# adaLN layer with head-mixing attention and a mixture of experts: LayerNorm modulation moved from the normed rows into the key weights and rank-one terms

### What is the reference?

```
mod = silu(c) @ wmod                      # per sequence: sa, ca, ga, sb, cb, gb, each of 1024 channels
h = layernorm(x) * (1 + ca) + sa
q, k, v = h @ Wq, h @ Wk, h @ Wv          # 16 heads of 64
energy[a, b] = sum over rows s, d of q[a, s, d] * k[b, s, d]     # 16 x 16 per sequence
attention = softmax(energy / 8)           # over b
x = x + ga' * (concat_heads(attention @ v) @ Wo + bo)
h = layernorm(x) * (1 + cb) + sb
x = x + gb' * top-2-of-8 mixture of experts(h)
```

### Which lines change?

The kernel now stores only the normed rows z, with no scale or shift, and takes the Gram matrix of z. With c = 1 + ca and s = sa, h = z diag(c) + 1 s^T, so that h^T h = diag(c) (z^T z) diag(c) + rank-one terms of u = the column sums of z and of s. The key weights are multiplied by c by channel (key_weights), the eviction of G Wk by c again, and the rest enters as one-row matmuls (urow, prow) in gk and in energy_rows. u comes from a VectorE sum over each transposed tile (tile_sums); the transposed tiles, which the value product reads, are modulated by channel later (modulate). ScalarE does the norming pass (normed1); an x buffer is given back only behind it, and a tile's factors are computed behind the next tile's statistics. The two first wmod blocks, Wk and Wq are now converting loads put on GpSimd's DMA queue at the start, with no wait; scale and shift are made by channel (two groups of 64 two-column matmuls) between the Gram stage of sequence 0 and the tiles of sequence 1. The row of ga is made much later, that of gb behind 14 of the 16 value blocks. gk of sequence 0 is packed two to a tile into the last 8 tiles of sequence 1.

The diff, cut to its core (buffers, semaphores and unchanged neighbours left out):

```diff
-        def mod_first():
-            def part(j, n, k, ps):
+        def mod_first(j):
+            W, ps = ((WM3, psG), (WM7, psC[:, 512:1024]))[j]
+            t.wait_ge(d_wm[j], 16)
+            for c in range(NCHUNK):
+                for k in range(NCHUNK):
+                    m = t.matmul(ps[:, 2 * c:2 * c + 2], W[:, k, 128 * c:128 * c + 128],
+                                 csil[:, k, :], start=(k == 0), stop=(k == NCHUNK - 1))
+            m.then_inc(t_md, 1)
...
+        def k_rows(n):
+            t.wait_ge(v_sm, 5 * n + 5)
+            if n == 0:
+                t.wait_ge(d_wk, 16)
+            t.wait_ge(s_r, 6 * n + 2)
+            for k in range(NCHUNK):
                 for h in range(2):
-                    m = t.matmul(halves(ps)[h],
-                                 csil[:, k, n:n + 1].to_broadcast([128, 128]),
-                                 WMB[j][:, k, 512 * h:512 * h + 512],
+                    m = t.matmul(psR[n][h], scw[:, k, 32:65], halves(WK[:, k, :])[h],
                                  start=(k == 0), stop=(k == NCHUNK - 1))
-                if k == NCHUNK - 1:
-                    m.then_inc(t_md, 1)
-            t.wait_ge(s_sil, 1)
+            m.then_inc(t_r, 1)
...
             for j in range(NCHUNK):
-                t.matmul(ps, G[:, j, 128 * i:128 * i + 128], halves(WK[:, j, :])[h],
+                t.matmul(ps, G[:, j, 128 * i:128 * i + 128], halves(AK[n][:, j, :])[h],
                          start=(j == 0), stop=False)
-            t.matmul(ps, idS[:], halves(WK[:, i, :])[h], start=False, stop=True).then_inc(t_t, 1)
+            t.matmul(ps, idS[:], halves(AK[n][:, i, :])[h], start=False, stop=False)
+            t.matmul(ps, urow[n][0:1, 128 * i:128 * i + 128], halves(prow[n][0:1, :])[h],
+                     start=False, stop=True).then_inc(t_t, 1)
...
+        def energy_rows(n):
+            for b in range(NCHUNK):
+                m = t.matmul(psG[:, 0:128], urow[n][32:33, 128 * b:128 * b + 128],
+                             prow[n][32:33, 128 * b:128 * b + 128],
+                             start=False, stop=(b == NCHUNK - 1))
             m.then_inc(t_e, 1)
...
-        mod_first()
+        t.wait_ge(s_sil, 1)
         for i in range(NT):
             turn(i)
             gram_first(i)
-            if i == ROW2_AT:
-                mod_row(2)
         for c in range(4):
             gram_rest(0, c)
+        t.wait_ge(s_g, GE)
+        mod_first(1)
+        mod_first(0)
         for w in range(NT):
             turn(NT + w)
-            if w % 2 == 0 and w // 2 < NCHUNK - 1:
-                gram_turn(0, w // 2)
-            gk(0, w)
-            if w:
-                energy(0, w - 1)
+            if w < NCHUNK - 1:
+                gram_turn(0, w)
+            if w in ROWS_AT:
+                (u_row, k_rows, q_row)[ROWS_AT.index(w)](0)
+            a = 2 * (w - G_K)
+            if a >= 0:
+                gk(0, a)
+            if a >= 1:
+                energy(0, a - 1)
             gram_first(NT + w)
+            if a >= 0:
+                gk(0, a + 1)
+                energy(0, a)
         energy(0, NT - 1)
+        energy_rows(0)
         for c in range(4):
             gram_rest(1, c)
-            if c == 1:
+            if c == 0:
+                u_row(1)
+            elif c == 1:
                 mid_sel(0)
+                k_rows(1)
+            elif c == 2:
+                q_row(1)
...
+        energy_rows(1)
+        mod_row(2)
         mod_row(4)
         gate_shift()
...
                 mid_att(1)
-            if v == 4:
-                mod_row(5)
             if 5 <= v < 13:
                 fold(1, v - 5)
+            if v == 13:
+                mod_row(5)
...
+        def tile_sums(i):
+            n, u = divmod(i, NT)
+            v.wait_ge(s_T, i + 1)
+            if n and u == 0:
+                v.wait_ge(v_sm, 1)
+            v.reduce_sum(usum[:, :, u:u + 1],
+                         H1T[n][u // 8][:, :, 128 * (u % 8):128 * (u % 8) + 128],
+                         axis=AX.X).then_inc(v_u, 1)
+        def sums(n):
+            b = 5 * n
+            v.wait_ge(v_u, NT * (n + 1))
+            v.wait_ge(v_cs, 2)
+            if n == 0:
+                v.wait_ge(v_one, 4)
+            else:
+                v.wait_ge(t_r, 3)
+            v.reduce_sum(ucol, usum, axis=AX.X).then_inc(v_sm, 1)
+            v.wait_ge(v_sm, b + 1)
+            v.tensor_copy(ucolb, ucol).then_inc(v_sm, 1)
+            v.tensor_tensor(wcol, ucol, ccol[:, :, n], ALU.mult).then_inc(v_sm, 1)
+            v.tensor_copy(scw[:, :, 32], scol[:, :, n]).then_inc(v_sm, 1)
+            v.wait_ge(v_sm, b + 3)
+            v.scalar_tensor_tensor(scw[:, :, 64], scol[:, :, n], float(SEQ), wcol,
+                                   ALU.mult, ALU.add).then_inc(v_sm, 1)
+        def key_weights(n):
+            if n == 0:
+                v.wait_ge(d_wk, 16)
+            else:
+                v.wait_ge(t_r, 5)
             for k in range(NCHUNK):
-                v.wait_ge(d_wm[1][k], 16)
-                v.tensor_copy(WMB[1][:, k, :], WM[:, 1, k, :]).then_inc(v_wc, 1)
-            v.wait_ge(t_md, 3)
-            v.tensor_scalar_add(ca1rep[0], psC, 1.0).then_inc(v_rep, 1)
-            v.wait_ge(t_md, 4)
-            v.tensor_scalar_add(ca1rep[1], psA, 1.0).then_inc(v_rep, 1)
+                v.tensor_scalar(AK[n][:, k, :], WK[:, k, :], ccol[:, k, n:n + 1], None,
+                                ALU.mult).then_inc(v_a, 1)
+        def modulate(n, h, k):
+            if h == 0 and k == 0:
+                v.wait_ge(s_T, NT * (n + 1))
+                v.wait_ge(v_u, NT * (n + 1))
+            a = H1T[n][h][:, k, :]
+            v.tensor_scalar(a, a, ccol[:, k, n:n + 1], scol[:, k, n:n + 1],
...
-        def ln_norm(i):
-            n, u = divmod(i, NT)
-            b = LN * i
-            x, c = xb[i % 3], lnst[i % 3]
-            if i == 0:
-                v.wait_ge(v_rep, 1)
-            v.scalar_tensor_tensor(t1, x, c[:, 12:13], ca1rep[n],
-                                   ALU.subtract, ALU.mult).then_inc(v_ln, 1)
+        def ln_factors(i):
+            c = lnst[i % 3]
             v.wait_ge(s_ln, i + 1)
-            v.reciprocal(c[:, 15:16], c[:, 14:15]).then_inc(v_ln, 1)
-            v.wait_ge(v_ln, b + 6)
-            if u == 0:
-                v.wait_ge(s_rep, n + 1)
-            if i == 8:
-                v.wait_ge(d_z, 64)
-            if n:
-                v.wait_ge(t_gb, u + 1)
-            v.scalar_tensor_tensor(HR[:, u, :], t1, c[:, 15:16], sarep[n],
-                                   ALU.mult, ALU.add).then_inc(v_ln, 2)
+            v.reciprocal(c[:, 15:16], c[:, 14:15]).then_inc(v_f, 1)
+            v.wait_ge(v_f, 2 * i + 1)
+            v.tensor_scalar(c[:, 13:14], c[:, 12:13], c[:, 15:16], -1.0,
...
-        ln_stats(0)
-        mod_first()
         for i in range(NU):
+            ln_stats(i)
             if i:
-                ln_stats(i)
-            ln_norm(i)
-            if i == ROW2_AT + 1:
-                mod_row(2)
+                ln_factors(i - 1)
+            if i >= 3:
+                tile_sums(i - 3)
+            if i == NT + 2:
+                by_channel()
+                sums(0)
+            if i == NT + 7:
+                key_weights(0)
+        ln_factors(NU - 1)
+        for i in range(NU - 3, NU):
+            tile_sums(i)
+        sums(1)
         energies(0)
         block_diagonal(0)
+        key_weights(1)
         mod_row(3)
         for k in range(8):
             folded(0, k)
+            modulate(0, k // 4, 2 * (k % 4))
+            modulate(0, k // 4, 2 * (k % 4) + 1)
+        mod_row(2)
         mod_row(4)
         gates()
         energies(1)
         block_diagonal(1)
-        mod_row(5)
         for k in range(8):
             folded(1, k)
+            modulate(1, k // 4, 2 * (k % 4))
+            modulate(1, k // 4, 2 * (k % 4) + 1)
+        mod_row(5)
         for n in range(N_SEQ):
             gate_weights(n)
...
+        def normed1(i):
+            n, u = divmod(i, NT)
+            c = lnst[i % 3]
+            s.wait_ge(v_f, 2 * (i + 1))
+            if i == 8:
+                s.wait_ge(d_z, 64)
+            if n:
+                s.wait_ge(t_gb, u + 1)
+            s.activation(HR[:, u, :], xb[i % 3], AF.Identity, bias=c[:, 13:14],
+                         scale=c[:, 15:16]).then_inc(s_hr, 1)
+        def rows_out(n, j):
+            to, p = ((urow[n], slice(0, 1)), (prow[n], slice(0, 33)),
+                     (urow[n], slice(32, 33)))[j]
+            s.wait_ge(t_r, 3 * n + j + 1)
+            for h in range(2):
+                s.activation(halves(to)[h][p, :], psR[n][h][p, :], AF.Copy).then_inc(s_r, 1)
...
+            elif n:
+                s.wait_ge(t_e, NE)
             s.activation(tsb[w % 2], halves(psC)[1] if n == 0 else halves(psC)[w % 2],
-                         AF.Copy).then_inc(s_t, 1)
+                         AF.Copy, scale=ccol[:, i, n:n + 1]).then_inc(s_t, 1)
...
```

(160 more changed lines are left out.)

101 lines of the change are left out of this document (32 added, 69 removed).

### What did one profiled run look like?

How to read it: one execution, slowest core, us unless ns; L and a number is a source line. 1 busy time by engine, 2 the same in 40 slices (tenths; PEclk the granted TensorE clock), 3 DMA queues, 4 the chain that set the end, 5 groups by cost and what they waited for, 6 DMA issues and landing times.

```text
span 1062.8 us, 16635 instructions; the slowest of 8 cores (1049.4 to 1062.8 us)
## 1 busy us (share of the span) xinstructions
PE 869.1 (82%) x5168; PEld 424.6 (40%) x5264; DVE 442.8 (42%) x763; ACT 471.2 (44%) x998; POOL 218.8 (21%) x182
## 2 busy tenths in 40 slices
PE   3535478898999898899767845798999998999994
PEld 0112244455544443444335413443444443444441
DVE  1458877931214633433676434632222222222221
ACT  3112124442344544556422324264665665665562
POOL 0200000000000000000000201233555555455552
PEclk9767789999999999999888876799999999999997
DMA  9899722366483299654899792456998989898888
GB/s 268 183 233 216 150 93 88 113 110 91 78 136 64 28 213 229 213 179 160 181 233 237 187 267 44 78 98 125 188 161 157 169 158 185 165 167 159 155 166 129
DMA packets 58697, 166.14 MB, mean 156 GB/s; under 512 B 7660, under 2 KB 7660, under 8 KB 58616
## 3 DMA queue, kind: packets, MB, share of 16 engines
q0 software_dynamic: 35536, 95.01, 53.2%
q1 hardware_dynamic: 23080, 70.06, 20.3%
HBM read 131.06 MB, written 67.64 MB: 187 GB/s over the span
## 4 chain that ended last, share of the span: by engine, by line
DMA 42%; PE 31%; issue 11%; DVE 9%; ACT 3%; SPq 2%; POOL 1%; DVEq 0%; POOLq 0%; ACTq 0%; another core or an unknown queue 0%
DMA out<-ysb,idx 26%; DMA xo<-x 8%; PE psC L514 5%; PE psA L579 3%; DMA out<-xo 3%; PE psA L596 3%; PE psB L596 2%; DMA WM<-wmod 2%; PE psA L447 2%; DVE lnst L937 2%; PE psB L579 2%; DMA xb<-x 2%; DVE lnst L843 2%; PE psA L692 2%; SPq L1460 1%
## 5 line engine op out<-in xcount | busy, mean ns | idle before, releaser
L1365 POOL DMA_INDIRECT out<-ysb,idx x78 | 123.2, 1579 | 227.9 <-DMA out<-ysb,idx 127.0
L1330 ACT ACTIVATE hgT<-psC,shift,scale 128x128 bf16<-128x128 bf16 x312 | 113.3, 469 | 89.1 <-PE psC L672 89.1
L692 PE MATMUL psA<-EXP,hgT 128*128 x622 | 147.1, 391 | 4.6 <-issue 4.3
L1330 ACT ACTIVATE hgT<-psT,shift,scale 128x128 bf16<-128x128 bf16 x312 | 113.3, 468 | 82.3 <-PE psT L672 82.3
L692 PE MATMUL psB<-EXP,hgT 128*128 x586 | 136.4, 385 | 3.4 <-issue 1.5
L1127 DVE SCALAR_TENSOR_TENSOR ysb<-psA,wsl,gb 128x1024 f32<-128x1024 f32 x39 | 50.0, 1283 | 140.8 <-PE psA L697 133.0
L1127 DVE SCALAR_TENSOR_TENSOR ysb<-psB,wsl,gb 128x1024 f32<-128x1024 f32 x39 | 50.1, 1284 | 134.0 <-PE psB L697 120.7
L692 PEld LDWEIGHTS psA<-EXP,hgT 128*128 128x128 bf16 x624 | 61.4, 101 | 74.1 <-issue 13.2
L692 PEld LDWEIGHTS psB<-EXP,hgT 128*128 128x128 bf16 x624 | 60.5, 99 | 68.3 <-issue 5.7
L1351 POOL DMA_INDIRECT hg<-h2scr,idx x78 | 77.3, 991 | 23.8 <-issue 22.2
L1337 POOL DMA_DIRECT2D EXP<-expw x8 | 7.0, 884 | 294.7 <-remote 144.7
(11 more groups left out here) (228 smaller groups left out, 1277.3 us busy)
## 6 DMA issues: line engine op xcount, KB each, us to landing
xb<-x SPq DMA_DIRECT2D x32, 512.0 KB, 4.7
xo<-x SPq DMA_DIRECT2D x32, 512.0 KB, 6.9
EXP<-expw POOLq DMA_DIRECT2D x8, 2048.0 KB, 38.1
out<-xo SPq DMA_DIRECT2D x32, 512.0 KB, 9.0
WM<-wmod SPq DMA_DIRECT2D x16, 512.0 KB, 18.7
h2scr<-h2b SPq DMA_DIRECT2D x32, 256.0 KB, 8.7
WMB<-wmod POOLq DMA_DIRECT2D x2, 2048.0 KB, 30.9
WM<-wmod POOLq DMA_DIRECT2D x2, 2048.0 KB, 24.5
```

The source lines that it names most:

```text
L692: t.matmul(halves(y)[h], hgT[i % 3][:, k, :], pieces[w][0], start=(k == 0), stop=False)
L1330: m = s.activation(hgT[i % 3][:, k, :], psH[i % 2][:, 128 * k:128 * k + 128], AF.Identity, bias=shift[:, k, n:n + 1], scale=scale[:, k, n: ...
L1365: g.indirect_dma_start(dout[n], bass.IndirectOffsetOnAxis(idx[n][:, j:j + 1], 0), ysb[i % NYS], None, compute_op=ALU.add).then_inc(d_y[n], 16)
```

### How fast was the old version?

| | |
|---|---|
| time, median of 3 runs | 1061.77 us (1060.54 to 1063.81) |
| profiled execution: time, span | 1064.41 us, 1062.8 us |
| spans of the 8 cores | 1049.4 to 1062.8 us |
| PE (TensorE matmul) busy | 869.1 us (82%) |
| DVE (VectorE) busy | 442.8 us (42%) |
| ACT (ScalarE) busy | 471.2 us (44%) |
| granted TensorE clock, mean | 0.92 |

### What did the forecast say?

VectorE was taken to pace the tiles up to 235 us, TensorE from there to the values. An opening 42 us shorter against 39 us given back, plus perhaps 1 us at the output, gave 1058 us, range 1040 to 1077.

### Faster or slower?

The edit cost 2.5% of the run time.

The changed kernel took 1089.17 us (1086.88 to 1092.05) beside 1062.79 us for the kernel before: 1.0246 times as long, 95% interval 1.0221 to 1.027, some 26 us more. The range of the prediction ended at 1077.

What follows compares the result with a forecast made beforehand.

Steps and rivals of the forecast that it cites:

- VectorE paces the tiles up to 235 us: Tiles of both sequences: statistics and modulating passes fill 3.9 us of a period near 4.4 us; TensorE sets time only afterwards.
- 42 us were forecast: Opening: the last tile's Gram work in sequence 0 begins near 103 us instead of near 145, 42 us earlier.
- an x landing of 7.0 us: Opening: two tiles cost one 7.0 us landing plus about 3.8 us, 5.4 us a tile, some 6 with a stall.
- 85 us for these tiles: Sequence 1: eight tiles near 4 us, three row products, eight tiles near 6.5 us; 85 instead of 73.5, 12 us given back.
- 3.5 for making scale and shift by channel: Scale and shift by channel: 64 matmuls in 1.75 us, twice, 3.5 us given back.
- its eight tiles of 6.5 us: Sequence 1's last eight tiles: two gk each, near 6.5 us a tile.
- 7.5 us for the row products behind sequence 1: Behind sequence 1's tiles: its row products give back 7.5 us on TensorE.
- 4 for its rank-one matmuls: Behind sequence 1's tiles: rank-one matmuls give back 4 us on TensorE.
- The ga row was priced at 5 us: Behind sequence 1: the late ga row and its wait give back 5 us.
- The late gb row was priced at 3 us: Before the output weights: the late gb row gives back 3 us.
- The key weights of sequence 1, priced at 4: Before sequence 1's gk: making its key weights gives back 4 us.
- The rival named for a slower kernel: Opening: x landings of 12 us, 8 us a tile, saving some 23 us, kernel 1077 us; slower overall given 0.35.

### Why was the prediction wrong?

**Main cause.** The change removed 36.4 us before the rest of the Gram work of sequence 0 (gram_rest) and put 62 us on TensorE's path behind it. The largest part of these is work for the rank-one terms. With the rank-one part left out the changed kernel took 0.9958 times the kernel before (0.9935 to 0.9981) instead of 1.0246, which is 31 us; the traces of the two put 26.4 us on it: 11.3 in the tiles of the second sequence, 8.7 in its gram_rest and 6.4 in its gk stage. The second cause is order alone: the kernel before, with its gk of sequence 0 packed two to a tile into the last eight tiles and nothing added, took 1.0096 times as long, about 10 us. Priced one at a time from traces, the rank-one part (26.4), the packing (11.8), the ga row made late (8.5), the load of the second shift's weights (7.4) and the making of scale and shift with the wait ahead of it (5.8) add up to 59.9 of the 62; that they don't overlap is not shown.

**What bounds the kernel.** That no tile could be modulated before 48 us was right. That VectorE paces the tiles up to 235 us fits sequence 0, where TensorE waited for VectorE in tile after tile, and was wrong for sequence 1. There, from 161 to 232 us, TensorE waited nowhere for VectorE, and 88% of the chain that ended last was TensorE's. So TensorE's work counted in full already in these tiles, and not only behind them, as the forecast had it. From the first output product to the end the two kernels took 697.1 and 698.7 us.

**The opening.** 42 us were forecast and 36.4 came, from an x landing of 7.0 us where the median was 8.2. The reasoning held: two tiles shared one landing, and when factors were made early enough for three to share it gram_rest began 10.5 us earlier still. The DMA engines then stood at a share of 1.04 instead of 0.91 and were probably the next limit; no run lightened their load. The Trainium skill ("DMA: Bandwidth & Descriptors", section "Queues, rings and completion order") says that each DMA engine takes turns between its queues by packets. The traces agree as far as they go: x tiles on one queue kept arriving beside four converting loads on the other, at more than twice the 3.5 us of a quiet stretch.

**The tiles of sequence 1: the step that failed.** The forecast had 85 us for these tiles, 12 more than before, and 3.5 for making scale and shift by channel; the stage grew by 33.9. The 3.5 measured 3.3, but behind a wait of 2.5 us for ScalarE that was priced at nothing. The tiles took 106.4 us (127.3 to 233.8 us, where gram_rest begins). The first eight took 47.4 us instead of 32, the other eight, with what runs right behind them, 59.0 instead of 52. Four things were missed:
- The row products among the first eight tiles stood in the sum at next to nothing: eight tiles at 4 us and eight at 6.5 are 84 of the 85. Behind sequence 1 the same forecast priced them at 7.5. They took 9.3 us of TensorE, and with the whole rank-one part left out these eight tiles were 5.9 us shorter.
- One-row matmuls in the packed tiles were priced as if they streamed like the others. They begin 0.32 us after the matmul ahead of them and hold the next up for 0.31. Without them the next follows at 0.22, so each costs 0.41 us. The eight packed tiles were 5.6 us shorter without them.
- The load of the second shift's weights was forgotten as a rival of the x tiles. It came due just there, at 128 us; one tile took 10.4 us to land, and TensorE stood idle for 7.9. With that load started only when 28 of the 32 tiles were normed, the stage was 7.4 us shorter.
- The eight tiles without gk had a granted clock of 0.77 on average, where the same tiles had 1.00 before (0.86 where packing alone had thinned them). A row product of 16 matmuls that takes 3.6 us at 2.4 GHz took 5.2 us there, behind 2.0 us of idle time and at a granted clock of 0.70. No price in the forecast had room for it.

The forecast did allow for packing (its eight tiles of 6.5 us). Packing alone measures 10 us, and spreading gk over twelve tiles with the same work takes 0.0085 of the ratio, 9 us, off.

**The rank-one part.** It was spread over several terms, and no sum was made of it: 7.5 us for the row products behind sequence 1, 4 for its rank-one matmuls, the rest inside the 12. As one term it would have read four row products of 3.6 us or more, 32 one-row matmuls at 0.41, two u rows and two sets of energy rows of 0.6 each: about 30 us, to be set against 42. The 7.5 were nearly right (3.6, 3.6 and 0.6 are 7.8; the stage gave 8.7, with the energy rows of sequence 0 in it), the 4 were 6.4.

**The late rows.** The ga row was priced at 5 us and took 8.5: 3.6 of matmuls and 4.9 in which TensorE waited for VectorE's four passes over a 2x1024 row. With the row moved behind the scale columns that wait was gone, and the trace took 5.3 us less from the last energies to the first output product. The late gb row was priced at 3 us, and the values stage grew by 0.5. The key weights of sequence 1, priced at 4, cost nothing that can be seen: VectorE made them in 3.85 us while ScalarE emptied the Gram banks, and gk waited 0.38 us, where it had waited 0.71 before.

**The way to the other side.** The rival named for a slower kernel was an opening at 8 us a tile. That did not happen: tiles came at about 6. It came out slower by what was added behind. With the three stages' real prices, 33.9 + 11.8 + 16.3 = 62.0 against 36.4, the sum is 25.6, and 27.7 with the 2.1 of the later stages, the difference of the two spans.

### What carries over to other kernels?

When an algebraic rewrite moves work from one engine to another, add up everything it puts on the receiving engine as one term, at the price that the smallest instructions really have, before weighing it against the wait that it removes. Look stage by stage at which engine the others wait for: shares of busy time of 81% and 89% (VectorE and TensorE in the first eight of these tiles) did not tell which one paced them, the waits did. Moving work between stretches is not free either: packing gave 5.8 us back where it thinned the tiles and cost 17.6 where it filled them. The thinned stretch also ran at a lower granted clock here, 0.86 instead of 1.00.

### What was unexpected in the hardware?

A matmul with one contracted row between full ones costs more than a full one. From the changed kernel's timeline, in a packed tile:

```profile
183.57 0.10 PEld L565 LDWEIGHTS psC<-A,idS 128*128 128x128 bf16 x1
183.78 0.38 PE L565 MATMUL psC<-A,idS 128*128 128x512 bf16 x1
184.09 0.09 PEld L566 LDWEIGHTS psC<-prow,urow 1*128 1x128 bf16 x1 [0.42 <-issue]
184.10 0.38 PE L566 MATMUL psC<-prow,urow 1*128 1x512 bf16 x1
184.41 0.23 PEld L574 LDWEIGHTS psG<-tsb,WQ 128*128 128x128 bf16 x4 [0.23 <-issue]
184.41 0.40 PE L574 MATMUL psG<-tsb,WQ 128*128 128x128 bf16 x4
```

The weight load of a full matmul starts 0.21 us before its matmul, under the one ahead (183.57 and 183.78). That of the one-row matmul starts only 0.01 us before it, 0.31 us behind the start of the full one, and the full load behind it waits in the same way. So two loads of 0.1 us come out of hiding for each one-row matmul. With the one-row matmuls left out, the same pair in the same place follows at 0.21 us instead of 0.63:

```profile
178.12 0.38 PE L567 MATMUL psC<-A,idS 128*128 128x512 bf16 x1
178.33 0.39 PE L575 MATMUL psG<-tsb,WQ 128*128 128x128 bf16 x4
```

Among themselves one-row matmuls don't pay this: the eight behind the energies, of 128 columns each, take 0.62 us together. The Trainium skill ("TensorE: Matmul & The Clock Gate", section "Step-by-step: what each phase is for") says that weight loads are pulled ahead of running matmuls when the row groups don't conflict or the background buffer takes them. The full matmuls agree; between a full and a one-row operand the trace shows no pull-ahead. Why was not tried.
